# Presetting a second layer's bias in PSUM on VectorE for every chunk, and moving a small PSUM copy to ScalarE

### What does this kernel compute?

```
h = silu(silu(e @ W1 + b1) @ W2 + b2)
g = sigmoid(silu(e @ G1 + g1) @ G2 + g2)
y = 2 * x + segment_sum(h * g, dst)
out = (y - mean(y)) / sqrt(var(y) + 1e-5)
```

### Which lines change?

- VectorE presets the bias for every chunk, in two copies of 512 elements: the Silu half ahead of the message, once ScalarE has read that half, the Tanh half behind the message. TensorE's bias matmuls go, and GpSimd's splitting of the bias at the start with them.
- The copy of the segment sums into `staged` goes from VectorE to ScalarE, between Tanh and the next chunk's first Silu.
- The build of the next one-hot waits for the segment sums of the chunk before.
- The node features are loaded and added a little earlier in each group of four chunks.
- At the end, square root and reciprocal are done for two groups of nodes at a time, and two fewer warming matmuls are issued.

```diff
# ScalarE, step(j, s)
                     second(s, silu_ready, gate_ready)
+                if exists(c - 1):
+                    act.wait_ge(seg_done, c)
+                    wait(act, sums_added, c * 2 - 4)
+                    act.activation(staged[(s - 1) % 2][:, :, :], p_first[(s - 1) % 2][:, :, 0:WINDOW], ACT.Copy)\
+                       .then_inc(sums_staged, 1)
                 if exists(c + 2):
...
# VectorE
-            def preset(biased):
-                dve.tensor_copy(p_second[0][:, :, :, :], bias_two[:, :, :].rearrange("p k (o d) -> p k o d", o=1)
-                                .broadcast_to([P, 2, 2 * TILES, D])).then_inc(biased, 1)
+            def preset(s, o, biased):
+                dve.tensor_copy(p_second[s % 2][:, o, :, :], bias_two[:, o, :].rearrange("p (k d) -> p k d", k=1)
+                                .broadcast_to([P, 2 * TILES, D])).then_inc(biased, 1)
...
-                if exists(c) and s % 2 == 0:
+                if exists(c):
+                    presets = exists(c + 2)
+                    if presets:
+                        dve.wait_ge(silu_ready, c + 1)
+                        preset(s, 0, biased)
                     gated(c, s)
-                if exists(c - 1):
-                    dve.wait_ge(seg_done, c)
-                    wait(dve, sums_added, c * 2 - 4)
-                    dve.tensor_copy(staged[(s - 1) % 2][:, :, :], p_first[(s - 1) % 2][:, :, 0:WINDOW])\
-                       .then_inc(sums_staged, 1)
-                if exists(c) and s % 2 == 1:
-                    gated(c, s)
-                if s % 2 == 0 and exists(c) and exists(c + 2):
-                    preset(biased)
+                    if presets:
+                        preset(s, 1, biased)
...
                 if exists(c + 1):
                     if s == 3 or isinstance(j, int) and c == -1:
                         dve.wait_ge(rel_ready, j + 1 + (s + 1) // BODY)
+                    wait(dve, seg_done, c)
                     hot(s + 1, rel[:, bass.ds(c + 1, 1), :], onehot_ready)
...
# TensorE, second(s, second_done)
-                for o in range(2 if s % 2 else 0):
-                    rows = slice(D * o, D * o + D)
-                    for m in range(2):
-                        pe.matmul(p_second[s % 2][D * m:D * m + D, o, :, :], bias_ones[rows, :],
-                                  bias_rows[rows, :].rearrange("p (o n) -> p o n", o=1).broadcast_to([D, 2 * TILES, D]),
-                                  start=True, stop=False, skip_group_check=True)
...
# TensorE, main loop
                     sums_of(c, s)
-                    if s % 2 == 0:
-                        pe.wait_ge(biased, j * (BODY // 2) + (s // 2 + 2))
+                    pe.wait_ge(biased, c * 2 + 6)
                     pe.wait_ge(gate_ready, c + 1)
                     second(s + 2, second_done)
```

More of the change, by code:

```diff
@@ L32 @@
 assert FINALS * FINAL == BLOCKS and CHUNKS % BODY == 0 and CHUNKS <= HALF
-assert BLOCKS == CHUNKS // BODY
+assert BLOCKS == CHUNKS // BODY and FINALS % 2 == 0 and DIRECT == 2
 def build(nc, x_nodes, x_edges, dst_firsts, dst_tiles, first_weights, second_weights, b_first, b_second, out):
@@ L72, in build @@
         b1g1 = sb("b1g1", [P, 1])
-        bias_in = sb("bias_in", [P, D])
         bias_two = sb("bias_two", [P, 2, D])
[L75 to L78, removed]
         warm_rows = sb("warm_rows", [P, P], bf16)
@@ L124, in build @@
         iota_ready, consts = sem("iota_ready"), sem("consts")
-        warm_rows_ready, bias_ones_ready, bias_step = sem("warm_rows_ready"), sem("bias_ones_ready"), sem("bias_step")
+        warm_rows_ready = sem("warm_rows_ready")
         first_begun, second_begun, seg_begun = sem("first_begun"), sem("second_begun"), sem("seg_begun")
@@ L133, in build @@
         onehot_ready, msg_ready = sem("onehot_ready"), sem("msg_ready")
-        biased, bias_two_in, bias_in_ready, second_warm = (sem("biased"), sem("bias_two_in"), sem("bias_in_ready"),
-                                                           sem("second_warm"))
+        biased, bias_two_in, second_warm = sem("biased"), sem("bias_two_in"), sem("second_warm")
         w_biased = sem("sweep_biased")
@@ L227, in _ @@
             load_x(0, 3)
+            load_nodes(0)
             for j in range(1, 3):
@@ L232, in _ @@
                     load_x(j, s)
-                wait(sp, x_added, j - 1)
-                load_nodes(j - 1)
+                if j > 1:
+                    sp.wait_ge(x_added, j - 1)
+                    load_nodes(j - 1)
                 sp.wait_ge(rel_ready, j)
@@ L275, in _ @@
             pool.memset(warm_rows[:, :], 1.0).then_inc(warm_rows_ready, 1)
[L277 to L281, removed]
             pool.memset(fours[:, :], 4.0).then_inc(fours_ready, 1)
@@ L286, in _ @@
             pool.memset(sums[:, ZEROS[0]:ZEROS[1]], 0.0).then_inc(sums_zero, 1)
[L287 to L306, removed]
             pool.wait_ge(starts_in, 16)
@@ L324, in add_nodes @@
                 pool.wait_ge(x_scaled, b + 1)
-                pool.wait_ge(sums_added, b * (2 * BODY) + 4)
+                wait(pool, sums_added, b * (2 * BODY))
                 pool.tensor_tensor(sums[0:D, cols], sums[0:D, cols], x_t[:, :], ALU.add).then_inc(x_added, 1)
@@ L329, in add @@
                 c = b * BODY + s
+                if s == 0:
+                    add_nodes(b)
                 at = window_starts(c)
@@ L332, in add @@
                 for h in range(2):
-                    if s == 2 and h == 0:
+                    if s == 0 and h == 0:
                         pool.wait_ge(x_added, b + 1)
@@ L337, in add @@
                                        staged[s % 2][:, h, :], ALU.add).then_inc(sums_added, 1)
-                if s == 1:
-                    add_nodes(b)
             pool.wait_ge(sums_zero, 2)
@@ L358, in _ @@
                 if not is_direct(f):
-                    pool.wait_ge(rstd_ready, f + 1)
+                    pool.wait_ge(rstd_ready, f // 2 + 1)
                     pool.wait_ge(y_copied, copies(f))
@@ L413, in _ @@
                            .then_inc(y_copied, 1)
-                if f:
-                    cols = slice((f - 1) * FINAL, f * FINAL)
+                if f and f % 2 == 0:
+                    cols = slice((f - 2) * FINAL, f * FINAL)
                     act.wait_ge(summed, f)
@@ L451, in step @@
                     dve.wait_ge(second_warm, 1)
-                    preset(biased)
+                    for k in range(2):
+                        for o in range(2):
+                            preset(k, o, biased)
                     dve.wait_ge(dst_t_in, 16)
@@ L456, in step @@
                     dve.wait_ge(iota_ready, 1)
-                if exists(c) and s % 2 == 0:
-                    gated(c, s)
-                if exists(c - 1):
-                    dve.wait_ge(seg_done, c)
-                    wait(dve, sums_added, c * 2 - 4)
-                    dve.tensor_copy(staged[(s - 1) % 2][:, :, :], p_first[(s - 1) % 2][:, :, 0:WINDOW])\
-                       .then_inc(sums_staged, 1)
-                if exists(c) and s % 2 == 1:
-                    gated(c, s)
-                if s % 2 == 0 and exists(c) and exists(c + 2):
-                    preset(biased)
+                if exists(c):
[3 more added lines that the diff above has]
+                        preset(s, 0, biased)
+                    gated(c, s)
+                    if presets:
+                        preset(s, 1, biased)
                 if s == 3 and exists(c + 1):
@@ L531, in chunk_work @@
                 dve.wait_ge(w_gate, c + 1)
-                preset(w_biased)
+                for o in range(2):
+                    preset(0, o, w_biased)
                 message(0, w_msg)
@@ L550, in before @@
                 dve.wait_ge(sums_added, HALVES)
-                preset(w_biased)
+                for o in range(2):
+                    preset(0, o, w_biased)
                 dve.sem_inc(w_added, 1)
                 dve.sem_inc(w_target, 1)
-            sweep(dve, chunk_work, [(w_target, 3 + WINDOWS), (w_biased, 1), (w_msg, 1), (w_onehot, WINDOWS),
+            sweep(dve, chunk_work, [(w_target, 3 + WINDOWS), (w_biased, 2), (w_msg, 1), (w_onehot, WINDOWS),
                                     (w_half, WINDOWS), (w_added, WINDOWS)], before,
@@ L563, in variance, with inverse, direct @@
                 dve.tensor_reduce(stat[:, 0, cols], sq[f % 2][:, :, :], AX.X, ALU.add).then_inc(summed, 1)
-            def inverse(f):
-                cols = slice(f * FINAL, (f + 1) * FINAL)
-                dve.wait_ge(std_ready, f + 1)
+            def inverse(n):
+                cols = slice(2 * n * FINAL, (2 * n + 2) * FINAL)
+                dve.wait_ge(std_ready, n + 1)
                 dve.reciprocal(stat[:, 2, cols], stat[:, 1, cols]).then_inc(rstd_ready, 1)
-                if is_direct(f):
-                    dve.wait_ge(rstd_ready, f + 1)
```

(27 more changed lines are left out.)

### Where does the old version spend its time?

One profiled execution on the slowest core, in us unless ns is written; L12 is line 12 of the kernel. 1 busy time (PEld: TensorE's weight loads), 2 busy tenths in 40 slices (PEclk: granted clock), 3 DMA queues, 4 the chain that ended last, 5 costly groups with the idle time before them and its releaser, 6 DMA issues.

```text
span 978.5 us, 99765 instructions
## 1 busy us (share of the span) xinstructions
PE 962.2 (98%) x41957; PEld 735.8 (75%) x41958; DVE 838.8 (86%) x1710; ACT 835.1 (85%) x1216; POOL 369.0 (38%) x1017
## 2 busy tenths in 40 slices
PE   7999999999999999999999999999999999999996
PEld 4777777777777777777777777777777777777775
DVE  5788888888888888888888888888888888888885
ACT  4888888888888888888888888888888888888885
POOL 7333333333333333333333333333333333333333
PEclk9999999999999999999999999999999999999998
DMA  4344444444344444444344444444444444444423
GB/s 127 102 113 113 120 115 112 114 116 118 111 113 113 118 116 113 114 115 119 112 113 112 116 118 114 113 114 119 114 113 111 116 117 116 113 113 117 116 60 135
DMA packets 81169, 111.41 MB, mean 114 GB/s; under 512 B 22529, under 2 KB 30977, under 8 KB 81154
## 3 DMA queue, kind: packets, MB, share of 16 engines
q1 hardware_dynamic: 80578, 111.03, 41.0%
q10 hardware_dynamic: 576, 0.16, 0.1%
HBM read 107.95 MB, written 3.21 MB: 114 GB/s over the span
## 4 chain that ended last, share of the span: by engine, by line
PE 96%; DVE 1%; POOL 1%; issue 1%; ACT 0%; POOLq 0%; ACTq 0%
PE p_second L625 38%; PE p_first L606 36%; PE p_first L637 18%; PE p_second L617 4%; DVE stat L563 1%; DVE y L199 0%; POOL sums L286 0%; PE p_first L584 0%; DVE stat L568 0%; PE p_second L721 0%; ACT sq L409 0%; POOL bias_rows L303 0%; POOL bias_ones L280 0%; DVE chunk_outside L515 0%; DVE most_outside L516 0%
## 5 line engine op out<-in xcount | busy, mean ns | idle before, releaser
L336 POOL TENSOR_TENSOR sums<-sums,staged 128x48 f32 x784 | 267.0, 341 | 567.1 <-DVE staged L463 500.2
L625 PE MATMUL p_second<-w2g,hidden 64*64 64x64 f32 x25088 | 452.2, 219 | 4.6 <-issue 2.6
L625 PEld LDWEIGHTS p_second<-w2g,hidden 64*64 64x64 f32 x25088 | 441.5, 135 | 12.5 <-issue 6.3
L374 ACT ACTIVATE hidden<-p_first,b1g 128x1024 f32<-128x1024 f32 x392 | 438.6, 1119 | 4.8 <-PE p_first L606 4.8
L606 PE MATMUL p_first<-x_in,w1g 64*64 64x512 f32 x3136 | 426.7, 601 | 0.4 <-issue 0.3
L637 PEld LDWEIGHTS p_first<-onehot,msg 64*64 64x64 f32 x12544 | 262.7, 134 | 212.4 <-issue 204.9
L378 ACT ACTIVATE silu<-p_second 128x512 f32<-128x512 f32 x392 | 234.1, 597 | 125.2 <-PE p_second L625 125.2
L431 DVE SCALAR_TENSOR_TENSOR msg<-gate,silu 128x512 f32<-128x512 f32 x392 | 271.2, 692 | 77.5 <-ACT gate L379 65.9
L637 PE MATMUL p_first<-onehot,msg 64*64 64x48 f32 x12544 | 260.8, 217 | 1.2 <-issue 1.0
L424 DVE TENSOR_TENSOR onehot<-iota,rel 128x384 f32<-128x384 f32 x392 | 248.3, 633 | 14.5
L436 DVE COPY p_second<-bias_two 128x1024 f32<-128x1024 f32 x196 | 238.5, 1217 | 0.0
(11 more groups left out here) (56 smaller groups left out, 87.3 us busy)
## 6 DMA issues: line engine op xcount, KB each, us to landing
x_in<-x_edges SPq DMA_DIRECT2D x392, 256.0 KB, 2.7
x_t<-x_nodes SPq DMA_DIRECT2D x98, 32.0 KB, 2.5
out<-y SPq DMA_DIRECT2D x14, 224.0 KB, 2.6
dst_t<-dst_tiles SPq DMA_DIRECT2D x98, 16.0 KB, 2.1
dst_first<-dst_firsts SPq DMA_DIRECT2D x2, 98.0 KB, 3.3
w1g<-w_first ACTq DMA_DIRECT2D x1, 64.0 KB, 3.3
bias_two<-b_second ACTq DMA_DIRECT2D x1, 64.0 KB, 4.0
w2g<-w_second ACTq DMA_DIRECT2D x1, 32.0 KB, 3.6
```

The lines of the kernel that those rows point to most:

```text
L336: pool.tensor_tensor(sums[:, bass.ds(at[h], WINDOW)], sums[:, bass.ds(at[h], WINDOW)], staged[s % 2][:, h, :], ALU.add).then_inc(sums_adde ...
L374: act.activation(hidden[s % 2][:, :, :], p_first[s % 2][:, :, :], ACT.Silu, bias=b1g1[:, 0:1])\
L625: last = pe.matmul(p_second[s % 2][D * h:D * h + D, o, t, :], hidden[s % 2][rows, h, edges], w2g2[rows, :], start=False, stop=True, skip_g ...
```

### How long did it take before?

| | |
|---|---|
| time, median of 3 runs | 980.12 us (980.04 to 980.87) |
| the profiled execution | 980.61 us, its span 978.5 us |
| TensorE matmul busy | 962.2 us (98%) |
| VectorE busy | 838.8 us (86%) |
| ScalarE busy | 835.1 us (85%) |
| GpSimd busy | 369.0 us (38%) |
| chain that ended last | TensorE 96%, of it the second layer's matmuls 38% and its bias matmuls 4% |

### What happened to the run time?

Run time went up by 9.8%.

| | before | after |
|---|---|---|
| time, median | 980.5 us (980.04 to 981.3, 4 runs) | 1080.74 us (1066.92 to 1083.81, 4 runs) |
| ratio to before | | 1.098 (95% interval 1.091 to 1.106) |
| the profiled execution | 980.61 us, span 978.5 us | 1080.72 us, span 1078.9 us |

The kernel became 100 us slower, where 42 us were forecast. The two medians alone give a ratio of 1.102; one of the four runs after took 1066.92 us.

The account below looks back on a forecast made before the run. VectorE was to become the bound at 2.49 us a chunk, 0.11 us above TensorE's 2.38; over 392 chunks that adds 43 us, with start and end moving a microsecond or two: 1022 us, range 1000 to 1042.

Parts of the forecast that it names:

- The waits that the change adds have slack of about a chunk, because buffers are double: In the loop: the added waits were given about a chunk of slack, with no cost in the forecast.
- VectorE as the new bound: In the loop: VectorE needs 2.49 us a chunk, 0.11 us above TensorE's pace before the change.
- A half preset: VectorE's copy of half the bias: 0.59 us, with an estimated fixed part of 0.06 us; four in two chunks, 2.36 us.
- The one-hot: VectorE's one-hot in the loop: keeps its mean of 633 ns, against 0.55 us undisturbed.
- What was to cost 43 us: VectorE's 0.11 us a chunk above TensorE's earlier pace, over 392 chunks.
- TensorE's relief: Bias matmuls off TensorE in the loop: 84.1 us or 0.21 us a chunk, letting it go at 2.17 us.
- The direction: Whole kernel: slower by over 0.2%, chance 0.84; faster by over 0.2%, 0.12; within 0.2%, 0.04.

### Why was the prediction wrong?

**The main cause of the slowdown is a step of the change that the prediction passed over:** GpSimd adds the node features ahead of a group's first segment sums, though their load still comes late. With that order alone put back, the changed kernel takes 985.52 us instead of 1080.74: 95.2 of the 100.2 us. Two other cures, with that order kept, take back most of it as well: with the load issued two chunks earlier the kernel takes 982.09 us, with four staged buffers instead of two 995.43 us. The chain is load, GpSimd, full buffers, ScalarE's copy, TensorE's next first layer, which writes the buffer that the copy empties. In 96 groups of four chunks ScalarE's copy waited 158.9 us for GpSimd, and TensorE 117.0 us for the copy.

**"The waits that the change adds have slack of about a chunk, because buffers are double" is the step that failed.** Double buffers do give slack, two chunks from one use of a buffer to the next, 4.5 us at the undisturbed 2.26 us a chunk. But a buffer came free only 6.1 us after it was filled: 2.7 us to the landing of the features, 3.4 us of GpSimd's work. So the copy that wanted it stopped for 1.66 us in each group.

**The order hurts by how late it makes the copy.** In the kernel before, with GpSimd's order alone changed, it costs 10 us (989.89 us). There GpSimd's scaling of the features and the two operations behind it took 0.42, 0.45 and 0.44 us, against 0.84, 0.86 and 0.70 in the changed kernel, and the buffer came free after 5.1 us instead of 6.1. The copy waited 61.4 us in 96 groups, 0.64 us each; in the changed kernel with one preset cut short it was 1.04 us, and in the changed kernel 1.66. TensorE's first layer, which waits for the copy whichever engine makes it, stood idle for it 0.00, 0.61 and 1.22 us a group. Idle time understates the loss: where nothing stops it in the changed kernel, the first layer starts 0.21 us before the second layer ahead of it ends (504.13 us against 503.18 and 1.16). That the copy now sits on ScalarE, whose four steps fill 2.22 us of an undisturbed 2.26, may add to the cost; the copy alone was not moved back.

**VectorE as the new bound was right as a mechanism, too large as a size.** A half preset was put at 0.59 us from start to start and took 0.60. The one-hot was taken to keep its mean of 633 ns; it fell to 551 ns, 0.47 us from start to start, and these 0.08 us are nearly the whole miss: VectorE, forecast at 2.49 us a chunk, holds the changed kernel with GpSimd's old order at 2.40. What was to cost 43 us costs some 5 (985.52 us with GpSimd's old order, against 980.14 for the kernel before in the same session; 2 with the earlier load, 982.09 us). With GpSimd's old order and one of the two presets cut to an eighth the kernel takes 931.24 us, so the presets do hold it.

**TensorE's relief was put at nearly twice its size.** The 84.1 us are the busy time of the bias matmuls, 0.43 us for every four of them, but these run side by side with the segment sums ahead and the second layer behind. They delay the second layer by 0.22 us, in every second chunk, which is 0.11 us a chunk or 43 us. TensorE's pace without them is 2.26 us, not 2.17. With the short preset and GpSimd's old order TensorE is busy throughout again at that pace, and the kernel is 48 us below the one before (931.24 against 979.2 us in the same session).

**The direction was right mostly by luck:** of the 100 us, some 5 belong to the step that was argued, VectorE as the bound; the rest came from one that was passed over.

**How VectorE slows GpSimd** is seen in single rows. GpSimd's scaling of the features starts at 506.21 us, 0.09 us after a message with two inputs in SBUF, and takes 0.84 us; in the kernel with the early load its mean is 400 ns. A sum added beside a preset (509.36 us, within a preset from 508.98) takes 0.28 us. The Trainium skill, page "SBUF — State Buffer", section "Who interferes with whom", says that a VectorE instruction with two SBUF inputs contends with a GpSimd instruction that reads SBUF, that one with at most one SBUF input does not unless it runs in a two-port mode, and that the shared port pair is an exclusive lock. The trace agrees: 0.84 us beside a message, 0.28 us beside a preset. By that rule relieving VectorE of a preset would not shorten GpSimd's work of itself; yet with the short preset the scaling fell from 823 to 587 ns. The traces show the difference in where it begins. In both kernels nearly every scaling begins within a message or less than 0.15 us ahead of one (97 of 98 with the full preset, 93 with the short one), but with the full preset the message then has 0.57 us still to run in the mean, with the short one 0.34.

### What carries over to other kernels?

A change of order on an engine that is 38% busy can cost more than all that is moved on the busy ones: follow each buffer from its filling to its release, with the load that now stands in front, and compare that time with the period of its reuse. Do not carry an operation's time over from the kernel before when its neighbours change: GpSimd's scaling took 398 ns there and 823 ns in the changed kernel. Price what is taken from TensorE by the starts of the instructions around it, not by a busy time that overlaps theirs.

### What was unexpected in the hardware?

At the start of the kernel, the order in which GpSimd and VectorE began decided 5.8 us. VectorE's timeline of the changed kernel with the node features behind again, then GpSimd's:

```profile
5.97 5.95 DVE L471 TENSOR_SCALAR base<-dst_first 128x4 f32<-128x4 int32 x1 [0.70 <-DMA dst_first<-dst_firsts]
6.32 7.97 DVE L412 COPY p_second<-bias_two 128x512 f32<-128x512 f32 x4
```
```profile
5.55 2.81 POOL L278 TENSOR_SCALAR starts<-dst_starts 1x784 int32<-1x784 int32 x1 [0.79 <-DMA dst_starts<-dst_firsts]
8.32 3.58 POOL L280 MEMSET sums<- 128x4192 f32 x1
```

A conversion of four elements per partition takes 5.95 us there, until the end of two GpSimd instructions, of which the first began 0.42 us ahead of it; the presets behind it wait in order. In the profile of the changed kernel the conversion begins at 5.95 us, GpSimd at 6.19, and the conversion takes 0.17 us. The first four presets end at 14.29 us (6.32 and 7.97) in the one and at 8.51 us (6.03 and 2.48) in the other. Six profiles show this start: the changed kernel and the five made from it. In the four where GpSimd began first, by 0.02 to 0.43 us, the conversion took 5.94 to 6.35 us, in the two where VectorE began first 0.17 us. The Trainium skill, page "SBUF — State Buffer", section "Who interferes with whom", says of VectorE instructions in a two-port mode that whoever issues first gets the shared pair for the whole instruction; here VectorE waited for two in a row, and no row shows in which mode the conversion ran. The late start is part of the profiled execution of the kernel with the node features behind again (986.1 us), where 974 us were worked out from its steps.
